# The experts' up and gate projections with stationary weights: a transposed product straight from TensorE

## The chip, the cores and the metric

The kernel runs on one core of one Trainium2 chip. The metric is the device time of one execution in microseconds (us). The kernel before takes 513.35 us, the median of three runs that lie between 512.5 and 513.96. The profile is of one execution.

## The reference

The input is `x`, 8 images of 16 x 16 pixels with 256 channels in float32, that is 2048 tokens of 256 features. Two stages follow each other. The first normalises each pixel, forms q, k and v, attends along each row and each column of an image with a distance term, projects the sum and adds it to `x`. The change doesn't touch it. The second is a mixture of 8 experts, each token going to its best 2:

```python
scores = jnp.einsum('td,ed->te', xt, gate_w)
probs = jax.nn.softmax(scores, axis=-1)
expert_weights, expert_indices = jax.lax.top_k(probs, TOP_K)          # TOP_K = 2
expert_weights = expert_weights / expert_weights.sum(-1, keepdims=True)
x1 = jax.nn.silu(jnp.einsum('ti,eoi->teo', xt, w1))                   # 256 -> 1024
x3 = jnp.einsum('ti,eoi->teo', xt, w3)                                # 256 -> 1024
expert_outs = jnp.einsum('teo,eio->tei', x1 * x3, w2)                 # 1024 -> 256
sel = jnp.take_along_axis(expert_outs, expert_indices[:, :, None], axis=1)
out = jnp.einsum('tai,ta->ti', sel, expert_weights)
```

Here `xt` are the normalised tokens, `w1` makes the gate projection (through SiLU) and `w3` the up projection, and `w2` brings the product down to 256 features. The result is added to the tokens.

## The kernel before, in words

The kernel is written engine by engine: each engine has its own program in the order in which it runs, and semaphores (`wait_ge`, `then_inc`) tie the programs together. Nothing is reordered by a planner. The first stage runs image by image (`phase1`). Then VectorE, GpSimd and TensorE rank the tokens by expert and fill a table of tiles: each tile is 128 token slots of one expert, and an expert has at least 4 tiles. The bounds of each expert's tiles are read from memory by every engine, and `experts` loops over experts and their tiles with two sets of weights in turn (`par`).

Every number is kept as a sum of a high and a low part (names ending in `_hi` and `_lo`, type F32R), and `mm3` (lines 1057 to 1061) makes a product of three matmuls: high by high, high by low, low by high. Its first pair of operands is the stationary one, which TensorE loads (the profile's PEld rows), its second the moving one, whose columns stream. A matmul of the profile is named by its operands as out<-moving,stationary: `bank<-w_hi,xgT_hi` streams weights past loaded tokens.

One tile of the expert stage goes as follows. GpSimd gathers 128 token rows into `xg` by an indirect DMA (line 568). TensorE transposes them (`tokens`, line 1245), ScalarE copies them as `xgT_hi` (line 702), VectorE takes the rest as `xgT_lo` (line 986). The 1024 hidden features are done in four quarters of 256. For each quarter:

- `up` (line 1251), called once for each half k of the 256 input features, holds the tokens stationary and streams 512 columns of weights, 256 of the gate and 256 of the up projection. The product has tokens as rows and fills one bank of PSUM, `UP[q % 2]`.
- ScalarE applies SiLU to the gate half (`silu`, line 704), VectorE multiplies it with the up half into `hid` (`hidden`, line 989), in SBUF.
- `hidden_t` (line 1260) transposes `hid` on TensorE, two 128x128 blocks into PSUM (`HT`), since the way down needs hidden features on the partitions.
- ScalarE copies the high part (`hidden_hi`, line 709), VectorE subtracts to get the low one (`hidden_lo`, line 994).
- `down` (line 1267) holds these stationary and streams 256 columns of `w2T`, accumulating the tile's result in the bank `Y`.

VectorE weighs the result of a tile (`weighted`, line 999), and GpSimd adds it to the output by an indirect DMA (line 579). In the order of TensorE (`tile`, line 1278) the parts of different quarters and neighbouring tiles are interleaved, so that a product is wanted some matmuls after it was begun: the last quarter's way down is done in the next tile. The first three tiles of an expert also carry the preparation of the next expert's weights: SP loads them (line 418), VectorE transposes them in blocks (line 1017), ScalarE copies the high part (line 683), GpSimd takes the low part (line 387). The weights `w13_hi` and `w13_lo` have input features on the partitions and then the indices k, quarter, projection, 256 features.

At the start and at some waits TensorE runs transposes of the identity that nobody reads (`keep_warm`, line 1067). The gate logits of the routing (`gate`, line 1136) are full float32 matmuls with 8 moving columns.

Of the kernel before, what the change touches and what calls it, by code (L numbers as in the profile page):

```python
# [21 lines left out]
P = 128  # L22
# [7 lines left out]
KC = D // P  # L30
# [9 lines left out]
NQ = 4  # L40
QW = I // NQ
QC = QW // P
# [17 lines left out]
ALU = mybir.AluOpType  # L60
# [36 lines left out]
def build(nc, x, Wq, bq, Wk, bk, Wv, bv, Wo, bo, sigma, gate_w, w1, w2, w3, out):  # L97
# [4 lines left out]
    with ctx:  # L102
        def sb(name, shape, dt=F32, stack=ctx):
            return stack.enter_context(nc.sbuf_tensor(name, shape, dt))

        def sem(name):
            return ctx.enter_context(nc.semaphore(name))

        bank = [ctx.enter_context(nc.psum_tensor(f"bank{n}", [P, 512], F32)) for n in range(8)]
# [17 lines left out]
        xgT_hi = sb("xgT_hi", [P, KC, P], F32R)  # L127
        xgT_lo = sb("xgT_lo", [P, KC, P], F32R)

        w13_hi = [sb("w13_hi0", [P, KC, NQ, 2, QW], F32R)]  # L130
        w13_lo = [sb("w13_lo0", [P, KC, NQ, 2, QW], F32R)]
# [85 lines left out]
        def sbr(name, shape, dt=F32):  # L217
# [39 lines left out]
        w2T_lo.append(sb("w2T_lo1", [P, IC, D], F32R))  # L257
        wT = [sb(f"wT{n}", [P, 512]) for n in range(4)]
        gated = [sb(f"gated{n}", [P, QW]) for n in range(2)]
        hid = [sb(f"hid{n}", [P, QW]) for n in range(2)]  # L260
        hT_hi = [sb(f"hT_hi{n}", [P, QC, P], F32R) for n in range(NQ)]
        hT_lo = [sb(f"hT_lo{n}", [P, QC, P], F32R) for n in range(NQ)]

# [17 lines left out]
        x_in = [sem(f"x_in{n}") for n in range(3)]  # L281
        first_in = [sem(f"first_in{n}") for n in range(3)]
        raw_in = [sem(f"raw_in{n}") for n in range(3)]
        (prep_t, prep_hi, prep_lo, gathered, xg_t, xg_hi, xg_lo, up_mm, silu_ready, hid_ready, hid_t, hT_hi_ready,
         hT_lo_ready, down_mm, y_ready, scattered) = map(sem, (
             "prep_t", "prep_hi", "prep_lo", "gathered", "xg_t", "xg_hi", "xg_lo", "up_mm", "silu_ready", "hid_ready",
             "hid_t", "hT_hi_ready", "hT_lo_ready", "down_mm", "y_ready", "scattered"))
        waited_apart, lane_no_ready, last_rstd = map(sem, ("waited_apart", "lane_no_ready", "last_rstd"))
        onehots_first = sem("onehots_first")
        vo_ready = sem("vo_ready")  # L290
# [6 lines left out]

        FT, RK, TB = bank[0:4], PT, S

        UP, HT, Y, XG = bank[0:2], bank[2:4], bank[4], bank[5]  # L300

        def apart(eng):

# [295 lines left out]
        def _(act):  # L599
# [94 lines left out]
            for h in range(0, K * TT, TABLE_STEP):  # L694
                n = slice(h, h + TABLE_STEP)
# [11 lines left out]
                nc.scalar.activation(gated[q % 2][:], UP[q % 2][:, 0:QW], ACT.Silu).then_inc(silu_ready, 1)  # L707

            def hidden_hi(j, q):
                act.wait_ge(hid_t, j * NQ + q + 3)  # L710
                nc.scalar.activation(hT_hi[q][:], HT[q % 2][:, 0:QW].rearrange("p (c t) -> p c t", c=QC),  # L711
                                     ACT.Copy).then_inc(hT_hi_ready, 1)

            def tile(j, e, par, nth=None, first=False, more=False):
                units = iter(units_of(nth, e, more))

                def unit():
                    for n, u in units:
                        prep_hi_unit(n, u, 1 - par, wT)
                        break  # L720

                silu(j, 0)
                unit()
                unit()
                silu(j, 1)
                hidden_hi(j, 0)
                silu(j, 2)
                unit()
                hidden_hi(j, 1)
                hidden_hi(j, 2)  # L730
                silu(j, 3)
                tokens_hi(j + 1)
                hidden_hi(j, 3)
                unit()
# [6 lines left out]
        def _(dve):  # L741
# [212 lines left out]
            for h in range(0, K * TT, TABLE_STEP):  # L954
                n = slice(h, h + TABLE_STEP)
# [32 lines left out]

            def hidden(j, q):
                dve.wait_ge(silu_ready, j * NQ + q + 1)  # L990
                dve.wait_ge(hid_t, j * NQ + q + 1)
                nc.vector.tensor_tensor(hid[q % 2][:], UP[q % 2][:, QW:2 * QW], gated[q % 2][:], ALU.mult).then_inc(hid_ready, 1)  # L992

            def hidden_lo(j, q):
                dve.wait_ge(hT_hi_ready, j * NQ + q + 1)
                nc.vector.tensor_tensor(hT_lo[q][:], HT[q % 2][:, 0:QW].rearrange("p (c t) -> p c t", c=QC),  # L996
                                        hT_hi[q][:].bitcast(F32), ALU.subtract).then_inc(hT_lo_ready, 1)

            def weighted(nth):

                dve.wait_ge(down_mm, nth)
                dve.wait_ge(scattered, nth * 16)
                nc.vector.tensor_scalar(y_sb[:], Y[:, 0:D], slot_gate[:, bass.ds(nth - 1, 1)], None, ALU.mult).then_inc(y_ready, 1)  # L1003
# [15 lines left out]
            def tile(j, e, par, nth=None, first=False, more=False):  # L1019
                units = iter(units_of(nth, e, more))  # L1020

                def unit():
                    for n, u in units:
                        prep_unit(n, u, e + 1)
                        break

                unit()
                unit()
                hidden(j, 0)
                if not first:  # L1030
                    weighted(j)
                unit()
                hidden(j, 1)
                hidden_lo(j, 0)
                hidden(j, 2)
                unit()
                hidden_lo(j, 1)
                hidden_lo(j, 2)
                hidden(j, 3)
                tokens_lo(j + 1)  # L1040
                hidden_lo(j, 3)
# [7 lines left out]
        def _(pe):  # L1049
            def transpose(ps, src, n=P):  # L1050

                return nc.tensor.transpose(ps, src, ident[0:n, 0:n])  # L1052

            def mm(ps, lhsT, rhs, start, stop):
                return nc.tensor.matmul(ps, lhsT, rhs, start=start, stop=stop)  # L1055

            def mm3(ps, lhs, rhs, start, stop):

                mm(ps, lhs[0], rhs[0], start, False)
                mm(ps, lhs[0], rhs[1], False, False)  # L1060
                return mm(ps, lhs[1], rhs[0], False, stop)
# [3 lines left out]
            ends = [(c == 0, c == KC - 1) for c in range(KC)]  # L1065
# [8 lines left out]
            for dc in range(KC):  # L1074
                cols = slice(dc * P, (dc + 1) * P)
                for ec in range(KC):
                    ins = mm(bank[2][:, dc * D:(dc + 1) * D], wq_sb[:, ec, cols], wk_sb[:, ec, :], *ends[ec])
            ins.then_inc(setup_mm, 1)
            pe.wait_ge(wo_in, 16)
            for ec in range(KC):  # L1080
                for fc in range(KC):
                    ins = transpose(bank[0][:, ec * D + fc * P:ec * D + (fc + 1) * P], wo_sb[:, fc, ec:D:KC])
            ins.then_inc(setup_t, 1)
            pe.wait_ge(gate_in, 16)
            for c in range(KC):
                ins = transpose(bank[1][:, c * E:(c + 1) * E], gate_sb[:, c * P:(c + 1) * P], E)
            ins.then_inc(setup_t, 1)
            pe.wait_ge(v_in, 16 * 3)
            for dc in range(KC):
                for ec in range(KC):  # L1090
                    ins = mm(bank[3][:, dc:dc + 1], wk_sb[:, ec, dc * P:(dc + 1) * P], bq_col[:, ec:ec + 1], *ends[ec])
# [13 lines left out]
            for dc in range(KC):  # L1105
                cols = slice(dc * P, (dc + 1) * P)
                for ec in range(KC):
                    mm(bank[4 + dc][:, 0:D], wv_sb[:, ec, cols], woT[:, ec, :], *ends[ec])
                for ec in range(KC):
                    ins = mm(bank[4 + dc][:, D:D + 1], wq_sb[:, ec, cols], bk_col[:, ec:ec + 1], *ends[ec])  # L1110
# [4 lines left out]
            for ec in range(KC):  # L1115
                ins = mm(bank[6][:, D:D + 1], bq_bc[:, ec, :], bk_col[:, ec:ec + 1], *ends[ec])
# [115 lines left out]
            for n in range(K * TT):  # L1232
                if n % TABLE_STEP == 0:
# [3 lines left out]
                ins = mm(TB[:, 0:ENTRY * TCOLS], lanes1h[:, :, n], tiles1h[:, :, :, n].rearrange("p a l -> p (a l)"),  # L1237
                         n == 0, n == K * TT - 1)
# [1 line left out]
            keep_warm(WARM_ROWS)  # L1240


            pe.sem_inc(hid_t, 2)

            def tokens(j):
                pe.wait_ge(gathered, j * 16 + 16)
                for k in range(KC):
                    ins = transpose(XG[:, k * P:(k + 1) * P], xg[:, k:D:KC])
                ins.then_inc(xg_t, 1)

            def up(j, q, k, par):

                if k == 0:
                    pe.wait_ge(hid_ready, j * NQ + q + 1)
                w = [t[par][:, k, q, :, :].rearrange("p a w -> p (a w)") for t in (w13_hi, w13_lo)]
                ins = mm3(UP[q % 2][:], (xgT_hi[:, k, :], xgT_lo[:, k, :]), w, *ends[k])
                if k == KC - 1:
                    ins.then_inc(up_mm, 1)

            def hidden_t(j, q):  # L1260
                pe.wait_ge(hid_ready, j * NQ + q + 3)
                pe.wait_ge(hT_lo_ready, j * NQ + q + 1)
                for c in range(QC):
                    ins = transpose(HT[q % 2][:, c * P:(c + 1) * P], hid[q % 2][:, c * P:(c + 1) * P])
                ins.then_inc(hid_t, 1)

            def down(j, q, par):
                if q == 0:
# [9 lines left out]
            def tile(j, e, par, nth=None, first=False, more=False):  # L1278

                if nth == 0:  # L1280
                    pe.wait_ge(prep_lo, (e + 1) * UNITS)
                pe.wait_ge(xg_lo, j + 1)
                up(j, 0, 0, par)
                up(j, 0, 1, par)
                if not first:
                    down(j - 1, NQ - 1, 1 - par if nth == 0 else par)
                up(j, 1, 0, par)
                up(j, 1, 1, par)
                hidden_t(j, 0)
                up(j, 2, 0, par)  # L1290
                up(j, 2, 1, par)
                hidden_t(j, 1)
                down(j, 0, par)
                up(j, 3, 0, par)
                hidden_t(j, 2)
                up(j, 3, 1, par)
                tokens(j + 1)
                down(j, 1, par)
                down(j, 2, par)
                hidden_t(j, 3)  # L1300

            tokens(0)
            keep_warm(WARM_SPLIT)
# [26 lines left out]
```

## Time and profile before

| what | value |
|---|---|
| median of three runs | 513.35 us |
| the profiled execution, first to last instruction (its span) | 512.3 us |
| instructions | 10123 |
| TensorE matmul busy | 466.8 us (91%), 2841 |
| TensorE weight loads busy | 403.6 us (79%), 2842 |
| VectorE busy | 302.7 us (59%), 791 |
| ScalarE busy | 212.5 us (41%), 564 |
| GpSimd busy | 285.2 us (56%), 327 |
| mean granted TensorE clock | 0.939 |
| expert stage, first projection to last transpose | 149.35 to 497.97 us |

The span leaves out what lies around the instructions; the median of the timed runs is 1.05 us above it. Records of matmuls overlap, and their ends are modelled by the profile. What a matmul costs in a row of matmuls is therefore the distance from its start to the start of the next, read in the timeline. Shares of busy time are averages over stages with different limits.

### The profile page before, as it was taken

How to read it: one execution, taken by the hardware profiler on the slowest of the kernel's cores; microseconds unless marked ns; L12 is line 12 of the kernel's file. 1: busy time of each engine (PE TensorE's matmuls, PEld its weight loads, DVE VectorE, ACT ScalarE, POOL GpSimd, SP SyncE). 2: the span in 40 equal slices, each digit the busy share in tenths (PEclk: the TensorE clock that was granted, in tenths of full speed). 3: DMA queues.
4: the chain of work that ended last, by engine and by line, in shares of the span. 5: the costliest groups of instructions: out<-in, count | busy, mean ns of one | idle time of the engine just before them, and what ended most of it. 6: DMA issues, size and time to landing. Idle time of an engine off the chain costs nothing.

```text
span 512.3 us, 10123 instructions
## 1 busy us (share of the span) xinstructions
PE 466.8 (91%) x2841; PEld 403.6 (79%) x2842; DVE 302.7 (59%) x791; ACT 212.5 (41%) x564; POOL 285.2 (56%) x327
## 2 busy tenths in 40 slices
PE   5987999853999999999999999999999999999990
PEld 4987889842288888888887888888788888888880
DVE  2698999679356556646645654565565466444440
ACT  1234646523115535535534453454454345423330
POOL 6176675533235847847853884477587357732321
PEclk9798999875579999999999999999999999999995
DMA  7701111149005836836731782285286211111210
GB/s 230 294 1 44 63 61 61 63 98 190 0 22 99 164 58 104 157 70 103 150 78 20 126 168 40 47 147 127 37 150 130 41 20 20 32 29 32 31 20 10
DMA packets 81288, 42.75 MB, mean 83 GB/s; under 512 B 60809, under 2 KB 79121, under 8 KB 81009
## 3 DMA queue, kind: packets, MB, share of 16 engines
q1 hardware_dynamic: 73728, 32.64, 29.2%
q0 software_dynamic: 7088, 9.84, 11.0%
q8 instruction: 9, 0.15, 0.1%
q14 instruction: 15, 0.11, 0.1%
q10 hardware_dynamic: 448, 0.01, 0.1%
HBM read 33.30 MB, written 9.18 MB: 83 GB/s over the span
## 4 chain that ended last, share of the span: by engine, by line
PE 79%; DVE 10%; issue 3%; ACT 2%; DMA 2%; POOL 0%; SPq 0%; DVEq 0%; POOLq 0%
PE bank L1055 68%; PE bank L1052 11%; DMA wo_sb<-in_L_conv_Wo_dram 2%; DVE s_col L837 1%; ACT p_col L641 1%; DVE s_neg L848 1%; ACT p_row L643 1%; DVE prob L873 1%; DVE st L747 1%; DVE prob L869 1%; DVE s_top L847 1%; DVE pT_lo L817 1%; DVE v_lo L886 1%; DVE qT_lo L880 0%; DVE x_sb L855 0%
## 5 line engine op out<-in xcount | busy, mean ns | idle before, releaser
L1055 PE MATMUL bank<-w_hi,xgT_hi 128*128 128x512 f32 x288 | 122.6, 426 | 4.2 <-issue 4.0
L1055 PE MATMUL bank<-w_hi,xgT_lo 128*128 128x512 f32 x288 | 113.6, 394 | 0.0
L1055 PE MATMUL bank<-w_lo,xgT_hi 128*128 128x512 f32 x288 | 113.6, 394 | 0.0
L992 DVE TENSOR_TENSOR hid<-bank,gated 128x256 f32<-128x256 f32 x144 | 60.1, 418 | 80.0 <-ACT gated L707 79.8
L707 ACT ACTIVATE gated<-bank 128x256 f32<-128x256 f32 x144 | 55.5, 385 | 113.7 <-PE bank L1055 113.4
L996 DVE TENSOR_TENSOR hT_lo<-bank,hT_hi 128x256 fp32r<-128x256 f32 x144 | 59.8, 415 | 67.4 <-ACT hT_hi L711 67.4
L579 POOL DMA_INDIRECT out_dram<-y_sb,scatter_idx x36 | 57.6, 1601 | 74.3 <-DVE y_sb L1003 56.0
L1055 PE MATMUL bank<-w2T_hi,hT_hi 128*128 128x256 f32 x288 | 87.0, 302 | 0.9 <-DVE hT_lo L996 0.9
L711 ACT ACTIVATE hT_hi<-bank 128x256 fp32r<-128x256 f32 x144 | 55.0, 382 | 75.8 <-PE bank L1052 75.8
L387 POOL TENSOR_TENSOR w_lo<-wT,w_hi 128x512 fp32r<-128x512 f32 x56 | 78.2, 1706 | 9.9 <-ACT w_hi L683 9.9
L1055 PE MATMUL bank<-w2T_lo,hT_hi 128*128 128x256 f32 x288 | 81.3, 282 | 0.0
L1055 PE MATMUL bank<-w2T_hi,hT_lo 128*128 128x256 f32 x288 | 81.2, 282 | 0.0
L1055 PEld LDWEIGHTS bank<-w_hi,xgT_lo 128*128 128x128 f32 x288 | 54.1, 188 | 12.6
L1055 PEld LDWEIGHTS bank<-w_hi,xgT_hi 128*128 128x128 f32 x288 | 54.3, 189 | 11.0 <-issue 6.0
L1017 DVE STREAM_TRANSPOSE wT<-raw 128x512 f32<-128x512 f32 x84 | 56.7, 694 | 10.1 <-issue 10.1
L1055 PEld LDWEIGHTS bank<-w_lo,xgT_hi 128*128 128x128 f32 x288 | 54.6, 190 | 4.7
L1055 PEld LDWEIGHTS bank<-w2T_hi,hT_hi 128*128 128x128 f32 x288 | 54.8, 190 | 2.6 <-DVE hT_lo L996 1.2
L1055 PEld LDWEIGHTS bank<-w2T_lo,hT_hi 128*128 128x128 f32 x288 | 54.8, 190 | 1.5
L568 POOL DMA_INDIRECT xg<-normed_tokens,gather_idx x37 | 37.7, 1018 | 31.2 <-POOL gather_idx L565 30.3
L1052 PE MATMUL bank<-ident,hid 128*128 128x128 f32 x288 | 54.8, 272 | 0.0
L1055 PEld LDWEIGHTS bank<-w2T_hi,hT_lo 128*128 128x128 f32 x288 | 54.6, 190 | 0.0
L1052 PEld LDWEIGHTS bank<-ident,hid 128*128 128x128 f32 x288 | 38.9, 140 | 14.8 <-DVE hid L992 0.3
(213 smaller groups left out, 763.4 us busy)
## 6 DMA issues: line engine op xcount, KB each, us to landing
raw<-in_L_ffn_w_dram SPq DMA_DIRECT2D x84, 256.0 KB, 4.9
raw<-in_L_ffn_w_dram SPq DMA_DIRECT2D x3, 1024.0 KB, 13.5
out_dram<-x_sb SPq DMA_DIRECT2D x8, 256.0 KB, 2.1
normed_tokens<-xn SPq DMA_DIRECT2D x8, 256.0 KB, 2.2
x_sb<-in_x_dram SPq DMA_DIRECT2D x2, 512.0 KB, 7.0
x_sb<-in_x_dram SPq DMA_DIRECT2D x1, 1024.0 KB, 11.3
xg<-normed_tokens,gather_idx POOLq DMA_INDIRECT x37, 2.8
out_dram<-y_sb,scatter_idx POOLq DMA_INDIRECT x36, 3.9
```

Of the source, the lines that this page charges most:

```text
L387: ns.tensor_tensor(prep_dst(u, w13_lo[par], w2T_lo[par]), prep_src(u, banks), prep_dst(u, w13_hi[par], w2T_hi[par]).bitcast(F32), ALU.subt ...
L568: pool.indirect_dma_start(out=xg[:], out_offset=None, in_=xn2_dram, in_offset=bass.IndirectOffsetOnAxis(ap=gather_idx[:, 0:1], axis=0)).th ...
L579: pool.indirect_dma_start(out=out, out_offset=bass.IndirectOffsetOnAxis(ap=scatter_idx[:, 0:1], axis=0), in_=y_sb[:], in_offset=None, comp ...
L641: nc.scalar.activation(p_col[:, m, :], s_col[:, m, :], ACT.Exp, bias=s_neg[:, m, 1:2], accum_out=p_sum[:, m, 1:2])
L643: last = nc.scalar.activation(p_row[:, m, :], s_row[:, m, :], ACT.Exp, bias=s_neg[:, m, 0:1], accum_out=p_sum[:, m, 0:1])
L707: nc.scalar.activation(gated[q % 2][:], UP[q % 2][:, 0:QW], ACT.Silu).then_inc(silu_ready, 1)
L711: nc.scalar.activation(hT_hi[q][:], HT[q % 2][:, 0:QW].rearrange("p (c t) -> p c t", c=QC), ACT.Copy).then_inc(hT_hi_ready, 1)
L992: nc.vector.tensor_tensor(hid[q % 2][:], UP[q % 2][:, QW:2 * QW], gated[q % 2][:], ALU.mult).then_inc(hid_ready, 1)
L996: nc.vector.tensor_tensor(hT_lo[q][:], HT[q % 2][:, 0:QW].rearrange("p (c t) -> p c t", c=QC), hT_hi[q][:].bitcast(F32), ALU.subtract).the ...
L1017: nc.vector.transpose(dst, src).then_inc(prep_t, 1)
L1052: return nc.tensor.transpose(ps, src, ident[0:n, 0:n])
L1055: return nc.tensor.matmul(ps, lhsT, rhs, start=start, stop=stop)
```

## The change

The stationary and the moving operand of the up and gate projections change places: 128 columns of weights are held, and the 128 tokens stream. The product then has hidden features as rows, which is the form that the way down needs. So `hidden_t`, its semaphore `hid_t` and the SBUF tile `hid` go; VectorE writes the product of gate and up into PSUM (`HID`, the banks that `HT` had), and `hidden_hi` and `hidden_lo` read it from there. Each of the two projections of a quarter has two blocks of 128 hidden features, each with its own 128 columns of the bank. On ScalarE and VectorE the high and low parts of quarters 0 and 1 are taken one or two steps earlier in the order. `hidden_hi` waits for the product instead of the transpose, and `hidden` waits until the low part of the quarter before last has been taken from the same bank. The order of `tile` on TensorE stays but for the transposes that leave it.

```diff
-        hid = [sb(f"hid{n}", [P, QW]) for n in range(2)]
-        UP, HT, Y, XG = bank[0:2], bank[2:4], bank[4], bank[5]
+        UP, HID, Y, XG = bank[0:2], bank[2:4], bank[4], bank[5]
             def hidden_hi(j, q):
-                act.wait_ge(hid_t, j * NQ + q + 3)
-                nc.scalar.activation(hT_hi[q][:], HT[q % 2][:, 0:QW].rearrange("p (c t) -> p c t", c=QC),
+                act.wait_ge(hid_ready, j * NQ + q + 3)
+                nc.scalar.activation(hT_hi[q][:], HID[q % 2][:, 0:QW].rearrange("p (c t) -> p c t", c=QC),
                                      ACT.Copy).then_inc(hT_hi_ready, 1)
                 silu(j, 0)
                 unit()
+                hidden_hi(j, 0)
                 unit()
                 silu(j, 1)
-                hidden_hi(j, 0)
+                hidden_hi(j, 1)
                 silu(j, 2)
                 unit()
-                hidden_hi(j, 1)
                 hidden_hi(j, 2)
                 silu(j, 3)
             def hidden(j, q):
                 dve.wait_ge(silu_ready, j * NQ + q + 1)
-                dve.wait_ge(hid_t, j * NQ + q + 1)
-                nc.vector.tensor_tensor(hid[q % 2][:], UP[q % 2][:, QW:2 * QW], gated[q % 2][:], ALU.mult).then_inc(hid_ready, 1)
+                dve.wait_ge(hT_lo_ready, j * NQ + q + 1)
+                nc.vector.tensor_tensor(HID[q % 2][:, 0:QW], UP[q % 2][:, QW:2 * QW], gated[q % 2][:], ALU.mult).then_inc(hid_ready, 1)
                 hidden(j, 0)
                 if not first:
                     weighted(j)
+                hidden_lo(j, 0)
                 unit()
                 hidden(j, 1)
-                hidden_lo(j, 0)
+                hidden_lo(j, 1)
                 hidden(j, 2)
                 unit()
-                hidden_lo(j, 1)
                 hidden_lo(j, 2)
-            def up(j, q, k, par):
-                if k == 0:
-                    pe.wait_ge(hid_ready, j * NQ + q + 1)
-                w = [t[par][:, k, q, :, :].rearrange("p a w -> p (a w)") for t in (w13_hi, w13_lo)]
-                ins = mm3(UP[q % 2][:], (xgT_hi[:, k, :], xgT_lo[:, k, :]), w, *ends[k])
-                if k == KC - 1:
-                    ins.then_inc(up_mm, 1)
-            def hidden_t(j, q):
-                pe.wait_ge(hid_ready, j * NQ + q + 3)
-                pe.wait_ge(hT_lo_ready, j * NQ + q + 1)
-                for c in range(QC):
-                    ins = transpose(HT[q % 2][:, c * P:(c + 1) * P], hid[q % 2][:, c * P:(c + 1) * P])
-                ins.then_inc(hid_t, 1)
+            def up(j, q, par):
+                pe.wait_ge(hid_ready, j * NQ + q + 1)
+                for a in range(2):
+                    for c in range(QC):
+                        cols = slice(c * P, (c + 1) * P)
+                        for k in range(KC):
+                            ins = mm3(UP[q % 2][:, a * QW + c * P:a * QW + (c + 1) * P],
+                                      (w13_hi[par][:, k, q, a, cols], w13_lo[par][:, k, q, a, cols]),
+                                      (xgT_hi[:, k, :], xgT_lo[:, k, :]), *ends[k])
+                ins.then_inc(up_mm, 1)
                 pe.wait_ge(xg_lo, j + 1)
-                up(j, 0, 0, par)
-                up(j, 0, 1, par)
+                up(j, 0, par)
                 if not first:
                     down(j - 1, NQ - 1, 1 - par if nth == 0 else par)
-                up(j, 1, 0, par)
-                up(j, 1, 1, par)
-                hidden_t(j, 0)
-                up(j, 2, 0, par)
-                up(j, 2, 1, par)
-                hidden_t(j, 1)
+                up(j, 1, par)
+                up(j, 2, par)
                 down(j, 0, par)
-                up(j, 3, 0, par)
-                hidden_t(j, 2)
-                up(j, 3, 1, par)
+                up(j, 3, par)
                 tokens(j + 1)
                 down(j, 1, par)
                 down(j, 2, par)
-                hidden_t(j, 3)
```

## Rows read from the trace of the kernel before

**Rows 1.** The page: busy time, share and count of each engine; granted clock in tenths.

```profile
PE 466.8 (91%) x2841; PEld 403.6 (79%) x2842; DVE 302.7 (59%) x791; ACT 212.5 (41%) x564; POOL 285.2 (56%) x327
...
PEclk9798999875579999999999999999999999999995
```

**Rows 2.** The page: the chain that ended last, shares by line.

```profile
PE bank L1055 68%; PE bank L1052 11%; DMA wo_sb<-in_L_conv_Wo_dram 2%; DVE s_col L837 1%; ACT p_col L641 1%; DVE s_neg L848 1%; ACT p_row L643 1%; DVE prob L873 1%; DVE st L747 1%; DVE prob L869 1%; DVE s_top L847 1%; DVE pT_lo L817 1%; DVE v_lo L886 1%; DVE qT_lo L880 0%; DVE x_sb L855 0%
```

**Rows 3.** Waits of TensorE: line <- releaser: us in total, times, longest.

```profile
PE bank L1055 <- issue: 4.0, 7, 0.9
```

**Rows 4.** Stretch view of the expert stage: us; busy by engine; clock; DMA.

```profile
149.35:497.97 348.62, 344.58 (x2081) 299.91 (x2082) 190.94 (x442) 157.33 (x407) 211.32 (x226) 1.00 0.44 81
```

**Rows 5.** TensorE's groups by line and shape: busy, mean ns, idle before.

```profile
L1055 PE MATMUL bank<-w_hi,xgT_hi 128*128 128x512 f32 x288 | 122.6, 426 | 4.2 <-issue 4.0
...
L1055 PE MATMUL bank<-w2T_hi,hT_hi 128*128 128x256 f32 x288 | 87.0, 302 | 0.9 <-DVE hT_lo L996 0.9
...
L1052 PE MATMUL bank<-ident,hid 128*128 128x128 f32 x288 | 54.8, 272 | 0.0
```

**Rows 6.** Timeline of TensorE over a tile: start, us, instruction.

```profile
331.22 0.40 PE L1055 MATMUL bank<-w_hi,xgT_lo 128*128 128x512 f32 x1
331.45 0.39 PE L1052 MATMUL bank<-ident,xg 128*128 128x128 f32 x2
331.60 0.36 PE L1055 MATMUL bank<-w2T_hi,hT_hi 128*128 128x256 f32 x1
331.80 0.28 PE L1055 MATMUL bank<-w2T_lo,hT_hi 128*128 128x256 f32 x1
...
332.98 0.28 PE L1055 MATMUL bank<-w2T_hi,hT_lo 128*128 128x256 f32 x1
333.10 0.38 PE L1052 MATMUL bank<-ident,hid 128*128 128x128 f32 x2
333.24 0.48 PE L1055 MATMUL bank<-w_hi,xgT_hi 128*128 128x512 f32 x1
333.55 0.40 PE L1055 MATMUL bank<-w_lo,xgT_hi 128*128 128x512 f32 x1
...
334.71 0.28 PE L1055 MATMUL bank<-w2T_hi,hT_hi 128*128 128x256 f32 x1
...
341.12 0.36 PE L1055 MATMUL bank<-w2T_hi,hT_hi 128*128 128x256 f32 x1
```

**Rows 7.** Timeline of weight loads and matmuls at the gate logits.

```profile
52.13 0.98 PEld L1055 LDWEIGHTS bank<-gateT,xn2T 128*128 128x128 f32 x8
53.10 0.20 PEld L1052 LDWEIGHTS bank<-ident,prob 128*128 128x128 f32 x2
...
52.25 0.95 PE L1055 MATMUL bank<-gateT,xn2T 128*128 128x8 f32 x8
```

**Rows 8.** Timeline of TensorE, transposes ahead of the expert stage.

```profile
146.30 1.80 PE L1052 MATMUL bank<-ident 128*128 128x128 f32 x15
147.94 0.40 PE L1052 MATMUL bank<-ident,xg 128*128 128x128 f32 x2
```

**Rows 9.** Timelines of ScalarE and VectorE after a tile's last projection.

```profile
331.65 0.39 ACT L707 ACTIVATE gated<-bank 128x256 f32<-128x256 f32 x1 [0.31 <-PE bank L1055]
331.93 0.38 ACT L702 ACTIVATE xgT_hi<-bank 128x256 fp32r<-128x256 f32 x1
...
332.07 0.42 DVE L992 TENSOR_TENSOR hid<-bank,gated 128x256 f32<-128x256 f32 x1 [0.28 <-ACT gated L707]
332.41 0.41 DVE L986 TENSOR_TENSOR xgT_lo<-bank,xgT_hi 128x256 fp32r<-128x256 f32 x1
```

**Rows 10.** Timeline of TensorE, full-precision products of the setup.

```profile
5.43 3.75 PE L1055 MATMUL bank<-wk_sb,wq_sb 128*128 128x256 f32 x8 [0.72 <-DMA wk_sb<-in_L_conv_Wk_dram]
```

**Rows 11.** Stretch view of transposes ahead of the expert stage; columns as above.

```profile
142.00:143.00 1.00, 1.00 (x6) 0.91 (x5) 0.63 (x3) 0.00 (x0) 0.00 (x0) 0.50 0.00 0
...
146.00:147.00 1.00, 1.00 (x11) 1.00 (x10) 0.25 (x1) 0.00 (x0) 0.00 (x0) 0.98 0.43 131
```

More of the change, by code:

```diff
@@ L283, in build @@
         raw_in = [sem(f"raw_in{n}") for n in range(3)]
-        (prep_t, prep_hi, prep_lo, gathered, xg_t, xg_hi, xg_lo, up_mm, silu_ready, hid_ready, hid_t, hT_hi_ready,
+        (prep_t, prep_hi, prep_lo, gathered, xg_t, xg_hi, xg_lo, up_mm, silu_ready, hid_ready, hT_hi_ready,
          hT_lo_ready, down_mm, y_ready, scattered) = map(sem, (
              "prep_t", "prep_hi", "prep_lo", "gathered", "xg_t", "xg_hi", "xg_lo", "up_mm", "silu_ready", "hid_ready",
-             "hid_t", "hT_hi_ready", "hT_lo_ready", "down_mm", "y_ready", "scattered"))
+             "hT_hi_ready", "hT_lo_ready", "down_mm", "y_ready", "scattered"))
         waited_apart, lane_no_ready, last_rstd = map(sem, ("waited_apart", "lane_no_ready", "last_rstd"))
@@ L990, in hidden @@
                 dve.wait_ge(silu_ready, j * NQ + q + 1)
-                dve.wait_ge(hid_t, j * NQ + q + 1)
-                nc.vector.tensor_tensor(hid[q % 2][:], UP[q % 2][:, QW:2 * QW], gated[q % 2][:], ALU.mult).then_inc(hid_ready, 1)
+                dve.wait_ge(hT_lo_ready, j * NQ + q + 1)
+                nc.vector.tensor_tensor(HID[q % 2][:, 0:QW], UP[q % 2][:, QW:2 * QW], gated[q % 2][:], ALU.mult).then_inc(hid_ready, 1)
             def hidden_lo(j, q):
                 dve.wait_ge(hT_hi_ready, j * NQ + q + 1)
-                nc.vector.tensor_tensor(hT_lo[q][:], HT[q % 2][:, 0:QW].rearrange("p (c t) -> p c t", c=QC),
+                nc.vector.tensor_tensor(hT_lo[q][:], HID[q % 2][:, 0:QW].rearrange("p (c t) -> p c t", c=QC),
                                         hT_hi[q][:].bitcast(F32), ALU.subtract).then_inc(hT_lo_ready, 1)
@@ L1240, in _ @@
             keep_warm(WARM_ROWS)
-            pe.sem_inc(hid_t, 2)
             def tokens(j):
```

## The prediction

> **What bounds the kernel now.** I read the page's busy shares first: TensorE works 91% of the span, its weight loads 79%, and the granted clock stands at full speed from the second third on [rows 1]. The chain of waits comes next: 68% of the span hangs on the line of `mm3` [rows 2], so the end is set by TensorE itself and hardly by what it waits for; on that line its longest sum of waits inside the expert loop is 4.0 us of "issue" in 7 places, the seven changes of expert [rows 3]. The stretch view then shows the expert stage: 348.62 us of the 512.3, TensorE busy for 344.58 of them at clock 1.00, VectorE for 190.94, ScalarE for 157.33, GpSimd for 211.32 [rows 4]. A group with 8 instructions a tile counts 288, so there are 36 tiles [rows 5]. Durations in that view (426 ns for 512 columns, 302 for 256) overlap and can't be summed; what can be summed is the distance from start to start, and that is what the timeline is for [rows 6]:
> - 128x512, the projections: 333.55 to 334.71 over five, 0.232 us each.
> - 128x256, the way down: 331.80 to 332.98 over ten, 0.118 us each.
> - a pair of transposes: the pair follows the matmul of 332.98 by 0.118; the matmul after it has a record longer by 0.08, and counted back from its follower (333.55 - 0.232) it really starts at 333.318. So 0.22 for the pair.
>
> A tile is 24 x 0.232 + 24 x 0.118 + 5 x 0.22 = 5.57 + 2.83 + 1.10 = 9.50; the timeline has 331.60 to 341.12, 9.52. TensorE's stream is the tile, with no gap. The question is thus only what the new stream costs, start to start.
>
> **The change, part by part.**
>
> *Removed: the transposes.* Four pairs a tile at 0.22, 0.88 us. Over 36 tiles 31.7 us, all on the path.
>
> *The projections.* A quarter had 2 (k) x 3 (high and low parts) = 6 matmuls of 512 columns. It gets 2 (gate, up) x 2 (halves of 128 outputs) x 2 (k) x 3 = 24 of 128 columns. The columns that stream are the same, 3072 a quarter, but every matmul has its weight load (the page has 2841 matmuls and 2842 loads [rows 1], though in `mm3` two matmuls in a row share their stationary operand: the second loads it again). A tile goes from 24 to 96 such pairs, and the loads in all from 58 to 122.
>
> What does a pair of one 128-column load and one narrow matmul cost? Before has no F32R matmul of 128 columns. The nearest rows:
> - The gate logits: 8 matmuls of only 8 columns, with 128x128 loads, take 52.13 to 53.10, 0.121 us each [rows 7]. Next to nothing streams, so this is a price of the load.
> - Transposes of 128 columns in a long row at full clock: 146.30 to 147.94 over 15, 0.109 each [rows 8].
> - The way down, same types and same stage: 0.118 with 256 columns [rows 6].
>
> A load records 0.19 us but loads start 0.11 to 0.12 apart whatever streams beside them, 8, 128 or 256 columns. I read this as a floor: streaming hides behind the load up to some 256 columns, and from there the columns show (0.232 at 512). Narrowing from 512 to 128 columns falls below that floor. The price lies between 0.109 and 0.121; I take the middle, 0.115, since no one of the three is the same instruction.
>
> 96 x 0.115 = 11.04 us a tile where 5.57 stood: +5.47. Less the transposes' 0.88: +4.59 a tile, a tile of 14.11 us. Over 36 tiles +165 us. By 0.109 it is 10.46, +4.01, +144 us; by 0.121 it is 11.62, +5.17, +186 us.
>
> The Trainium skill speaks of such a pair too ("TensorE: Matmul & The Clock Gate", section "Back-to-back issue gap"): in a steady stream of load and matmul it gives some 81 ns at 128 columns and 131 ns at 512. By 81 ns the projections would be 7.78 us a tile, +1.33 after the transposes' saving, and the time near 561 us. The same sentence's 131 ns for 512 columns is not what stands here, 232 ns [rows 6], so I give its other figure little weight.
>
> *The element-wise part.* The numbers of instructions on ScalarE and VectorE stay; `hidden` writes PSUM instead of SBUF, which no row of before prices. It is off the path: VectorE has 348.62 - 190.94 = 158 us of room in the stage [rows 4], and 165 more come. The tightest place is the next tile's tokens, because SiLU of quarter 3, `hidden` and `tokens_lo` stand in one queue before them. The last projection starts at 331.22 and its SiLU at 331.65; `hid` follows at 332.07 and `xgT_lo` runs from 332.41, 1.17 us after SiLU's start to its end [rows 6, 9]. After the change the last projection's result comes about 0.3 after its start (a 256-column record is 0.28 [rows 6]), so the tokens are ready 1.5 us after it. TensorE spends 0.115 on that matmul, 0.22 on the tokens' transposes and 12 x 0.118 on two parts of the way down: 1.75 us. It doesn't wait, by 0.25. Were the PSUM write twice as long (+0.42), 0.17 x 36 = 6 us would show; could it be shorter, nothing is gained, as TensorE sets the end.
>
> *Waits moved.* `hidden_hi(0)` goes ahead of a preparation unit and of SiLU of quarter 1 on ScalarE, and waits for VectorE's product; `hidden_lo(0)` stands behind `weighted`, which waits for the previous tile's last part of the way down. Quarter 0's result is wanted only after `up(1)` and `up(2)`, 2 x 24 x 0.115 = 5.5 us later, and these links are each about 0.4 us long [rows 9], so nothing is late. TensorE loses the waits of `hidden_t` and gets none. Gathers, scatters, weight DMAs and GpSimd's preparation are issued as before and have half as long again to finish. What lies before and after the expert stage keeps its 163.7 us.
>
> *Sum.* 512.3 + 165 = 677 us of span for the profiled execution. The median of the runs shown is 1.05 above the span: 678.5 us.
>
> **The rivals.**
> 1. *Loads hidden altogether* (the case on the other side). If the loads of a stationary matrix run beside streaming however short it is, a pair costs its columns: 0.232/4 = 0.058, the projections stay at 5.57 a tile and the transposes' 31.7 us are pure gain: 482 us. It turns at a pair price of (5.57 + 0.88)/96 = 0.067 us; below it the kernel gets faster. For it: loads do overlap the previous matmul's record. Against it: the gate rows, which stream 8 columns and still take 0.121 [rows 7].
> 2. *A lower floor than the rows show*, because with 128 columns of F32R nothing else holds the load back, say the middle of 0.067 and 0.109, 0.088: 8.45 a tile, +2.0, 585 us. Against it: all three kinds of row lie at 0.109 or more. The Trainium skill's 81 ns, weighed above, would be of this kind. That a repeated stationary matrix isn't loaded again belongs here: 64 loads at 0.115 and 32 matmuls at 0.058 make 9.22 a tile, +2.77, 613 us; the count of loads speaks against it [rows 1].
> 3. *Narrow F32R streams slower.* Below 256 columns the trace has no F32R matmul at all, so a slower rate per column there can't be excluded. Its upper price is that of the full-precision setup products, 3.75 us for 8 records of 256 columns, 0.469 each [rows 10], 0.234 for half as many columns: 22.5 a tile, +16.0, 1090 us. For it: only that the case is unseen.
> 4. *TensorE's sequencer or its clock can't keep up.* 244 loads and matmuls a tile instead of 116; long rows at 0.109 last only a few microseconds before. At 0.13 a pair a tile is 12.48, +6.03, 730 us. Half the clock would double the whole stage, 36 x 14.11 more, 1190 us; but a stretch that holds only 128-column transposes went from clock 0.50 to 0.98 [rows 11], so a stream of that kind doesn't lose it. A stall at each turn of the loop as long as those at the changes of expert now, 4.0/7 = 0.57 us [rows 3], would add 29 x 0.57 = 17 us and stays inside my range.
>
> **How the numbers follow.** The load floor, 0.109 to 0.121: 80%, 657 to 700 us, forecast 678. Rival 1 5%, rival 2 6%, rival 3 4%, rival 4 5%. For 8 in 10 I take 645 to 720: a little under the lowest row (0.105 a pair gives 644) and the highest row with the loop stall on top (717). A difference under 0.3% can't be told from none in this kernel. Faster is rival 1 alone, 0.05; a price just at the turning point, out of rival 2, makes same 0.01; slower 0.94.
>
> **What would show it.** In the new profile, loads number 2842 + 36 x 64 = 5146; the projections' matmuls start 0.11 to 0.12 us apart with records near 0.27; the share of weight loads rises above that of before, and TensorE still has no waits in the expert loop; a tile is about 14.1 us and the stretch 514 us. A distance of 0.06 means rival 1, near 0.09 rival 2, over 0.2 rival 3; a distance of 0.115 inside a quarter with gaps between quarters would say that I mis-sized the chain of quarter 3. The prediction is wrong if the floor is not the load's.

## The result, and the profile after

The changed kernel takes 662.4 us, the median of four runs (662.26 to 662.94), against 513.49 us for the kernel before: 1.291 times as long, 95% interval 1.289 to 1.294. The profiled execution has a span of 660.5 us where before had 512.3, 148.2 more.

The page after: busy time by engine, the granted clock, and the chain by line (its first entries are what counts).

```profile
PE 619.4 (94%) x5145; PEld 601.4 (91%) x5146; DVE 309.6 (47%) x791; ACT 218.9 (33%) x564; POOL 286.1 (43%) x327
...
PEclk7889996559999999999999999999999999999997
...
PE bank L1054 79%; PE bank L1051 4%; DMA wo_sb<-in_L_conv_Wo_dram 1%; DVE s_col L836 1%; DVE st L746 1%; DVE prob L872 1%; DVE s_top L846 1%; DVE prob L868 1%; DVE x_sb L854 1%; ACT p_col L640 0%; DVE qT_lo L879 0%; DVE pT_lo L816 0%; DVE v_lo L885 0%; ACT p_row L642 0%; DVE s_row L839 0%
```

These answer to [rows 1, 2]. The loads number 5146, 64 more in each of 36 tiles, and it is their row that moved: 79% to 91% of the span. The line of `mm3` (now 1054) holds 79% of the chain instead of 68%, and the transposes' line falls from 11% to 4%. The clock of the expert stage is unchanged.

The expert stage from its first projection (stretch view; us, then busy time of TensorE, its loads, VectorE, ScalarE, GpSimd, then clock, DMA share, GB/s):

```profile
149.24:647.00 497.76, 497.76 (x4386) 497.76 (x4386) 197.96 (x443) 164.36 (x408) 212.09 (x226) 1.00 0.33 57
```

Against [rows 4] the stage is 149 us longer, at the same clock, and VectorE, ScalarE and GpSimd do the same work in it to within about 7 us. TensorE is busy in every microsecond; before had 4 us of gaps.

Two of the costliest groups after, with the idle time before each at the end of the row (the first of the three products of `mm3`, then VectorE's product, now into PSUM):

```profile
L1054 PE MATMUL bank<-xgT_hi,w_hi 128*128 128x128 f32 x1152 | 311.0, 270 | 0.1
...
L991 DVE TENSOR_TENSOR bank<-bank,gated 128x256 f32<-128x256 f32 x144 | 62.3, 433 | 257.6 <-ACT gated L706 257.6
```

Beside the first row of [rows 5], 288 matmuls have become 1152, and the 4.2 us of idle time before them, nearly all "issue", are 0.1.

TensorE's timeline over one tile (start, duration, instruction), to be read beside [rows 6]:

```profile
332.04 0.27 PE L1054 MATMUL bank<-xgT_lo,w_hi 128*128 128x128 f32 x1
...
337.17 0.28 PE L1054 MATMUL bank<-xgT_hi,w_lo 128*128 128x128 f32 x1
337.29 0.33 PE L1054 MATMUL bank<-w2T_hi,hT_hi 128*128 128x256 f32 x1
...
340.57 0.28 PE L1054 MATMUL bank<-xgT_hi,w_lo 128*128 128x128 f32 x1
340.69 0.47 PE L1051 MATMUL bank<-ident,xg 128*128 128x128 f32 x2
340.91 0.36 PE L1054 MATMUL bank<-w2T_hi,hT_hi 128*128 128x256 f32 x1
341.11 0.28 PE L1054 MATMUL bank<-w2T_lo,hT_hi 128*128 128x256 f32 x1
...
351.14 0.33 PE L1054 MATMUL bank<-w2T_hi,hT_hi 128*128 128x256 f32 x1
```

From 332.04 to 337.17 lie 46 steps: 0.1115 us each. The tokens' pair takes from 340.69 to 341.11 less 0.118, 0.30. The tile, from 337.29 to 351.14, is 13.85 us, and 96 x 0.1115 + 24 x 0.118 + 0.30 = 13.84: as before, TensorE's stream is the tile. Thirty-six tiles are 36 x (13.85 - 9.52) = 155.9 us longer. From this go 6 us at the changes of expert, which before lost and after does not, and about 1 us at the end, where before TensorE waited 0.9 us for the last quarter [rows 5].

The loss at a change of expert is read in the timeline of before, where a new expert's first tile begins:

```profile
186.61 0.38 PE L1052 MATMUL bank<-ident,hid 128*128 128x128 f32 x2
187.56 0.49 PE L1055 MATMUL bank<-w_hi,xgT_hi 128*128 128x512 f32 x1 [0.57 <-issue]
187.89 0.39 PE L1055 MATMUL bank<-w_lo,xgT_hi 128*128 128x512 f32 x1
```

The pair and one matmul need 0.22 + 0.232 of the 1.28 us from 186.61 to 187.89; 0.83 is lost, 7 times 5.8 us. The 0.57 of idle time in this place is also the mean of the seven, 4.0 / 7 [rows 3].

### The profile page after: what moved, and what is told of

It reads as the page before. It is cut to its first block, busy times and chain, and to the rows that moved or that the text cites. A ratio compares the mean times of both kernels' runs of the same rounds, so it can differ in the third digit from the quotient of the medians.

```text
span 660.5 us, 14550 instructions
## 1 busy us (share of the span) xinstructions
PE 619.4 (94%) x5145; PEld 601.4 (91%) x5146; DVE 309.6 (47%) x791; ACT 218.9 (33%) x564; POOL 286.1 (43%) x327
## 4 chain that ended last, share of the span: by engine, by line
PE 83%; DVE 9%; issue 2%; DMA 1%; ACT 1%; POOL 0%; SPq 0%; DVEq 0%; POOLq 0%
PE bank L1054 79%; PE bank L1051 4%; DMA wo_sb<-in_L_conv_Wo_dram 1%; DVE s_col L836 1%; DVE st L746 1%; DVE prob L872 1%; DVE s_top L846 1%; DVE prob L868 1%; DVE x_sb L854 1%; ACT p_col L640 0%; DVE qT_lo L879 0%; DVE pT_lo L816 0%; DVE v_lo L885 0%; ACT p_row L642 0%; DVE s_row L839 0%
## 5 line engine op out<-in xcount | busy, mean ns | idle before, releaser
L1054 PE MATMUL bank<-xgT_hi,w_lo 128*128 128x128 f32 x1152 | 316.7, 275 | 0.0
L1054 PE MATMUL bank<-xgT_lo,w_hi 128*128 128x128 f32 x1152 | 316.5, 275 | 0.0
L1054 PE MATMUL bank<-xgT_hi,w_hi 128*128 128x128 f32 x1152 | 311.0, 270 | 0.1
L1054 PEld LDWEIGHTS bank<-xgT_hi,w_hi 128*128 128x128 f32 x1152 | 221.0, 192 | 0.4 <-issue 0.4
L1054 PEld LDWEIGHTS bank<-xgT_hi,w_lo 128*128 128x128 f32 x1152 | 221.2, 192 | 0.0
L1054 PEld LDWEIGHTS bank<-xgT_lo,w_hi 128*128 128x128 f32 x1152 | 221.1, 192 | 0.0
L991 DVE TENSOR_TENSOR bank<-bank,gated 128x256 f32<-128x256 f32 x144 | 62.3, 433 | 257.6 <-ACT gated L706 257.6
L1016 DVE STREAM_TRANSPOSE wT<-raw 128x512 f32<-128x512 f32 x84 | 56.8, 695 | 10.1 <-issue 10.1
L386 POOL TENSOR_TENSOR w2T_lo<-wT,w2T_hi 128x512 fp32r<-128x512 f32 x28 | 39.5, 1561 | 25.5 <-ACT w2T_hi L682 25.5
L564 POOL COPY gather_idx<-slot_row 128x1 uint32 (+1 forms) x37 | 6.8, 184 | 98.6 <-PE bank L1051 87.8
```

The costliest lines, as they stand in the source:

```text
L386: ns.tensor_tensor(prep_dst(u, w13_lo[par], w2T_lo[par]), prep_src(u, banks), prep_dst(u, w13_hi[par], w2T_hi[par]).bitcast(F32), ALU.subt ...
L564: nc.gpsimd.tensor_copy(gather_idx[:], slot_row[:, bass.ds(j, 1)]).then_inc(gather_idx_set, 1)
L991: nc.vector.tensor_tensor(HID[q % 2][:, 0:QW], UP[q % 2][:, QW:2 * QW], gated[q % 2][:], ALU.mult).then_inc(hid_ready, 1)
L1016: nc.vector.transpose(dst, src).then_inc(prep_t, 1)
```

## The experiments

### Is it the load, or the narrow matmul?

0.1115 us for 128 columns can be a price of the load beside it, or a price of narrow streaming. The first three runs vary the one and the other within the changed kernel, the fourth cuts the matmuls of the kernel before. Each of the four has a single run; the kernel before spreads by less than 1% over all its runs (511.2 to 515.15).

```diff
 # e1_moving64: 64 columns stream
-ins = mm3(UP[q % 2][:, a * QW + c * P:a * QW + (c + 1) * P], (w13_hi[..., cols], w13_lo[..., cols]),
-          (xgT_hi[:, k, :], xgT_lo[:, k, :]), *ends[k])
+ins = mm3(UP[q % 2][:, a * QW + c * P:a * QW + c * P + P // 2], (w13_hi[..., cols], w13_lo[..., cols]),
+          (xgT_hi[:, k, 0:P // 2], xgT_lo[:, k, 0:P // 2]), *ends[k])
 # e2_load64: 64 columns are held
-cols = slice(c * P, (c + 1) * P)
+cols = slice(c * P, c * P + P // 2)          # product in UP[q % 2][0:P // 2, ...]
 # e3_moving256: 256 columns stream          # product in UP[q % 2][:, a * QW:(a + 1) * QW]
-(xgT_hi[:, k, :], xgT_lo[:, k, :])
+(xgT_hi[:].rearrange("p c t -> p (c t)"), xgT_lo[:].rearrange("p c t -> p (c t)"))
 # e4_split, from the kernel before: four matmuls of 128 columns for one of 512, all at the call for k = 1
-ins = mm3(UP[q % 2][:], (xgT_hi[:, k, :], xgT_lo[:, k, :]), w, *ends[k])
+for a in range(2):
+    for c in range(QC):
+        for n in range(KC):
+            ins = mm3(UP[q % 2][:, a * QW + c * P:a * QW + (c + 1) * P], (xgT_hi[:, n, :], xgT_lo[:, n, :]),
+                      (w13_hi[par][:, n, q, a, cols], w13_lo[par][:, n, q, a, cols]), *ends[n])
```

**Half the held columns.** 

> The changed kernel with only 64 weight columns held per matmul in the projections (half of the hidden features are left out); 128 tokens stream as before. Theory 1, the load sets the price, and in proportion to its columns: starts come about 0.06 us apart, now set by the 128 streaming columns, 3456 x 0.05 = 173 us less, 470 to 510 us. Theory 1 with a load whose price is fixed: 662 us. Theory 2, the streaming sets it: 662 us.

Measured: 487.05 us. The timeline of the run with 64 held columns:

```profile
329.88 0.22 PE L1054 MATMUL bank<-xgT_lo,w_hi 128*64 128x128 f32 x1
...
332.63 0.22 PE L1054 MATMUL bank<-xgT_hi,w_lo 128*64 128x128 f32 x1
```

46 steps in 2.75 us, 0.060 each, with the same 128 columns streaming. A slow rate of narrow F32R streaming is excluded as the cause of the 0.1115, and so is a load of fixed price: the price falls with the columns that are held. Whether the 0.060 is the price of the shorter load, this run doesn't tell, since the 128 streaming columns take nearly as long at the rate of [rows 6] (0.232 / 4 = 0.058). The Trainium skill ("TensorE: Matmul & The Clock Gate", section "LDWEIGHTS (loading the stationary operand)") gives a load its columns divided by 1.2 in nanoseconds, 107 for 128 columns; the 0.1115 measured here lies a little above that figure.

**Twice the streaming columns.** 

> The changed kernel with 256 columns streamed past each load in the projections: both halves k of the tokens stand side by side as the moving operand, so that the projection's sums are not those wanted. Theory 1, loads set the price up to some 256 columns: 0.118 us apart as on the way down, 3456 x 0.0065 = 22 us more, 680 to 690 us. Theory 2, a price per column: 0.223 apart, 385 us more, about 1047 us.

Measured: 685.43 us. The timeline of the run with 256 streaming columns:

```profile
331.11 0.28 PE L1054 MATMUL bank<-xgT_hi,w_hi 128*128 128x256 f32 x1
...
333.99 0.40 PE L1051 MATMUL bank<-ident,xg 128*128 128x128 f32 x2
```

24 steps in 2.88, 0.120 each: double the work for 0.0085 us more. Theory 1 gave 680 to 690.

**Half the streaming columns.** 

> The changed kernel with only 64 of the 128 tokens streamed in the projections (the other half of each product is left out); every weight load stays 128x128. Theory 1, the weight load sets the price of a pair whatever streams: starts stay 0.109 to 0.112 us apart and the time stays at 655 to 664 us. Theory 2, narrow F32R matmuls stream slowly (0.1115 us for 128 columns is a price per column, 0.87 ns each): 0.056 us apart, 36 x 96 x 0.056 = 193 us less, about 469 us.

Measured: 959.07 us, far outside both theories. The stretch view and the timeline of this run show why (columns as above):

```profile
149.60:151.30 1.70, 1.70 (x18) 1.70 (x17) 1.29 (x2) 0.00 (x0) 0.52 (x1) 1.00 0.23 55
151.30:153.00 1.70, 1.70 (x17) 1.70 (x16) 0.45 (x2) 1.17 (x4) 0.18 (x1) 0.93 0.06 22
153.00:155.00 2.00, 2.00 (x11) 2.00 (x11) 1.04 (x2) 0.62 (x2) 2.00 (x2) 0.50 0.00 0
...
399.65:403.28 3.63, 3.63 (x18) 3.63 (x19) 0.42 (x1) 0.21 (x1) 0.00 (x0) 0.50 0.00 0
```

```profile
149.73 0.28 PE L1054 MATMUL bank<-xgT_lo,w_hi 128*128 128x64 f32 x1
...
151.18 0.28 PE L1054 MATMUL bank<-xgT_hi,w_lo 128*128 128x64 f32 x1
...
399.65 0.40 PE L1054 MATMUL bank<-xgT_hi,w_hi 128*128 128x64 f32 x1
...
403.28 0.40 PE L1054 MATMUL bank<-xgT_hi,w_lo 128*128 128x64 f32 x1
```

While the clock is 1.00, 13 steps take 1.45 us, 0.1115 each, the price of 128 columns to the nanosecond: theory 1 holds for the pair. But at 153 us the granted clock falls to its lower level (0.50, 1.2 GHz), with TensorE busy without a pause since the stage began. It comes back for a few microseconds at a time (1.00 from 170 to 175 us) and falls again; over the run it is 0.63. Where it is 0.50, from 399.65 us, 17 steps take 3.63 us, 0.2135 each. So the price of a pair nearly doubles with half the clock, and this run lost the clock where the changed kernel kept it; why, no run shows. The theory of the pair was right, the forecast of the run wrong.

**The old places of the operands, cut.** 

> The kernel before, operands in their old places (tokens held, weights streaming) and with its transposes, but each matmul of 512 columns cut into four of 128, each with its own load. Theory 1, only the count of loads matters: 96 x 0.1115 + 24 x 0.118 + 5 x 0.22 = 14.6 us a tile, 36 x 5.1 more than before, 692 to 702 us. Rival: the loss comes from the change of places (weights as the held operand), and cutting alone costs nothing: 513 to 520 us.

Measured: 704.04 us, 2 us over the range of theory 1. TensorE's loads wait 0.2 us for `hid` in each of the 36 tiles, 6.6 us in all, which the sum had left out. The timeline of the cut kernel:

```profile
331.04 0.28 PE L1055 MATMUL bank<-w_hi,xgT_lo 128*128 128x128 f32 x1
...
333.39 0.28 PE L1055 MATMUL bank<-w_hi,xgT_lo 128*128 128x128 f32 x1
```

21 steps in 2.35, 0.112 each: the same price with the tokens held. The change of places adds nothing to the price of a pair; what costs is 96 loads a tile instead of 24.

### What were the transposes worth?

```diff
 # e8_no_transpose, from the changed kernel: the projections of the kernel before
-for a in range(2):
-    for c in range(QC):
-        ...
+for k in range(KC):
+    w = [t[par][:, k, q, :, :].rearrange("p a w -> p (a w)") for t in (w13_hi, w13_lo)]
+    ins = mm3(UP[q % 2][:], (xgT_hi[:, k, :], xgT_lo[:, k, :]), w, *ends[k])
```

> The change without its swap: projections as before (tokens held, 512 columns of weights streaming), all else as in the changed kernel, so that nothing transposes the product and the way down gets it in the wrong form. It prices the four pairs of transposes alone: 4 x 0.22 x 36 = 31.7 us less than before, and with the late wait gone the 6 us at the changes of expert too: 474 to 483 us. If the transposes were hidden anyway: 513 us.

Measured: 485.61 us, 0.946 of before (0.944 to 0.949), 27.5 us less than the 513.15 of before, and 2.6 us above the expected range. Where nothing is late, a tile takes 8.64 us, 0.88 less than the 9.52 of [rows 6], which is the four pairs:

```profile
165.06 0.36 PE L1054 MATMUL bank<-w2T_hi,hT_hi 128*128 128x256 f32 x1
...
173.70 0.36 PE L1054 MATMUL bank<-w2T_hi,hT_hi 128*128 128x256 f32 x1
```

The waits of TensorE's loads in this run name what is late next (us in total, times, longest):

```profile
PEld bank L1051 <- DMA xg<-normed_tokens,gather_idx: 10.9, 13, 1.3
```

With shorter tiles the gather of the next tile's tokens comes late in 13 of 36. 31.7 + 5.8 - 10.9 = 26.6 of the 27.5 us. The prices of the transposes and of the change of expert stand, but part of them can't be had without an earlier gather.

### Where did the loss at a change of expert go?

The changed kernel lost nothing there, and my sum had left the old loss in. A tile of the kernel before ends with `hidden_t(j, 3)`, which waits for a product made late in the tile. The next expert's bounds are read after that wait by TensorE's sequencer, which issues its instructions.

```diff
 # e5_late_wait, from the changed kernel, in down()
     for c in range(QC):
         n = q * QC + c
+        if q == NQ - 2 and c == QC - 1:
+            pe.wait_ge(hid_ready, j * NQ + NQ - 1 + 3)
```

> The changed kernel with one wait more: TensorE waits for quarter 3's product before the last three matmuls of a tile, as the kernel before waited for it ahead of its last transposes. The product is there by then, so TensorE itself isn't held up. In the kernel before, 0.83 us were lost at each of the 7 changes of expert, in the changed one nothing. Theory A, that late wait keeps TensorE's sequencer from reading the next expert's bounds ahead: the loss comes back, 7 x 0.83 = 6 us, 666 to 670 us. Theory B, it is the slower stream that leaves the sequencer its lead: 662.4 us, within 0.7.

Measured: 699.21 us in the profiled execution and 695.57 to 711.83 over four runs, past both theories. Waits of TensorE, then the three longest of the seven places in its timeline and one of the shorter:

```profile
PE bank L1054 <- issue: 5.1, 7, 1.0
```

```profile
204.97 0.32 PE L1054 MATMUL bank<-xgT_hi,w_hi 128*128 128x128 f32 x1 [0.74 <-issue]
...
341.59 0.32 PE L1054 MATMUL bank<-xgT_hi,w_hi 128*128 128x128 f32 x1 [1.01 <-issue]
...
421.39 0.32 PE L1054 MATMUL bank<-xgT_hi,w_hi 128*128 128x128 f32 x1 [0.60 <-issue]
478.17 0.32 PE L1054 MATMUL bank<-xgT_hi,w_hi 128*128 128x128 f32 x1 [0.97 <-issue]
```

The loss is back, in 7 places: theory A. The run without transposes says so from the other side: its stream is as wide as that of before, the late wait is gone, and TensorE has no wait of "issue" in it. But 5.1 us aren't the 36.9 us by which the span (697.4) grew. The stretch view behind the pause of 0.74:

```profile
204.00:206.00 2.00, 1.26 (x11) 1.06 (x11) 0.51 (x2) 0.00 (x0) 1.22 (x2) 1.00 0.14 35
206.00:208.00 2.00, 2.00 (x18) 2.00 (x18) 1.06 (x2) 0.00 (x0) 0.00 (x0) 0.89 0.08 31
208.00:210.00 2.00, 2.00 (x12) 2.00 (x11) 0.79 (x2) 1.79 (x4) 0.00 (x0) 0.50 0.00 0
...
224.00:226.00 2.00, 2.00 (x12) 2.00 (x12) 0.00 (x0) 0.04 (x1) 0.00 (x0) 0.50 1.34 202
226.00:230.00 4.00, 4.00 (x29) 4.00 (x28) 2.49 (x5) 1.63 (x4) 1.43 (x2) 0.74 0.40 59
230.00:235.00 5.00, 5.00 (x47) 5.00 (x46) 1.87 (x4) 2.12 (x5) 2.67 (x4) 1.00 0.09 26
```

After the pause of 0.74 us the clock is at its lower level from 208 us on and stays there until about 227, though TensorE is busy throughout; 20 us at half the pace lose 10. The clock is also below 1.00 after the pauses of 1.01 and 0.97, and not after those of 0.57 to 0.65. Three times 10 us and 5.1 us of pauses make 35 of the 37. A pause of this length doesn't always go with a loss of the clock. The kernel before has pauses as long (the longest 0.9 [rows 3]) and keeps clock 1.00 [rows 4]. The cut kernel streams 128 columns a load as this one does, has 3.5 us of "issue" in the same 7 places, and keeps it too; its timeline and stretch view at its longest pause:

```profile
343.28 0.32 PE L1055 MATMUL bank<-w_hi,xgT_hi 128*128 128x128 f32 x1 [0.79 <-issue]
```

```profile
345.00:350.00 5.00, 5.00 (x47) 5.00 (x47) 2.83 (x5) 1.83 (x5) 1.50 (x2) 1.00 0.00 0
350.00:365.00 15.00, 15.00 (x133) 14.81 (x133) 6.58 (x15) 5.38 (x14) 7.80 (x10) 1.00 0.56 87
```

So a pause of this length in a stream of 128 columns a load need not cost the clock. What sets the three places apart where it did stays open.

Can the kernel before be rid of the loss?

```diff
 # e6_late_transpose, from the kernel before, in TensorE's tile()
     up(j, 0, 0, par)
+    if not first:
+        hidden_t(j - 1, NQ - 1)
     up(j, 0, 1, par)
+    up(j, 1, 0, par)
     if not first:
         down(j - 1, NQ - 1, 1 - par if nth == 0 else par)
-    up(j, 1, 0, par)
     up(j, 1, 1, par)
     ...
-    hidden_t(j, 3)
 # e7_bound_late, from the kernel before: TensorE's experts written out
+    tile(begin, e, e % 2, 0, e == 0, e < E - 1)
+    end = pe.value_load(tile_bound[0:1, e + 1:e + 2], ...)
+    with pe.Fori(begin + 1, end) as j:
+        tile(j, e, e % 2)
+    begin = end
 # e9_bound_inside: as e7, but the bound is read inside that first tile
     up(j, 1, 1, par)
+    if nth == 0:
+        more.append(pe.value_load(tile_bound[0:1, e + 1:e + 2], ...))
     hidden_t(j, 0)
 # e10_product_first: as e9, and in VectorE's first tile of an expert
     unit()
-    unit()
     hidden(j, 0)
     weighted(j)
+    unit()                                    # and ScalarE's second unit behind silu(j, 1)
     unit()
```

> The kernel before, with the last quarter's transposes moved from the end of a tile into the next tile (behind the first half of its first projection) and that quarter's way down one half projection later. Theory A (the late wait at a tile's end costs the 0.83 us at a change of expert): the loss goes, or half of it, since the wait of the way down now stands last, 0.6 us earlier: 507 to 511 us. Theory B: 513.4 us, or more if the moved steps are late.

Measured: 518.67 us, 1.012 of before (1.009 to 1.014). Waits of TensorE in it:

```profile
PE bank L1052 <- DVE hid L992: 7.3, 6, 1.5
...
PE bank L1055 <- issue: 1.1, 3, 0.6
```

The "issue" of 4.0 fell to 1.1, and 7.3 us of waiting for `hid` took its place, in six of the seven changes of expert: VectorE reads its bounds too, behind `hidden_lo(j, 3)`, which the edit made later. The move lost more than it gained.

> The kernel before, with TensorE's loop over experts written out, so that an expert's first tile index comes from the last bound and the next bound is read only after that tile is issued. The transposes and their wait stay at the tile's end. If the 0.83 us at a change of expert are the reading of bounds in the sequencer: 507 to 509 us. If the wait itself, or the loop's branch, costs them: 513.4 us.

Measured: 514.96 us, 1.003 of before (1.002 to 1.005). The time alone would speak for the wait or the branch; the trace speaks for the reading. Of the 4.0 us of "issue" 0.2 in one place is left, though the late wait and the loop are still there. The gain went elsewhere: 3.2 us of waiting for `hid` in 6 places came in, and the reading now stands behind the late wait of an expert's first tile, so that the next tile begins late (0.41 us from the transposes at 197.79 to the matmul at 198.20, against 0.14 from 187.47 to 187.61 at a change of expert).

> The kernel before with TensorE's experts written out and the next bound read in the middle of an expert's first tile, between the second projection and the first transposes, where TensorE's queue is 2.5 us ahead. The stall at the start of an expert (0.83 us x 7) should go. But VectorE reads its own bounds at the same place (an idle 1.50 us in its timeline), then transposes two weight blocks (1.3 us), and only then makes quarter 0's product, so TensorE should wait for that product instead, some 0.5 us at each change: 510 to 513 us. If only TensorE's own reading counted: 507 to 508 us.

Measured: 511.73 us, 0.997 of before (0.995 to 0.999). Waits of TensorE and of VectorE:

```profile
PE bank L1052 <- DVE hid L992: 3.1, 6, 0.8
```

```profile
DVE wT L1017 <- issue: 10.1, 7, 1.8
```

As expected, TensorE's own stall is gone and a wait for `hid` half-way through the tile stands in its place. Ahead of that product VectorE idles, 10.1 us in 7 places; the kernel before has the same row, and I read it as VectorE's own reading of its bounds, which no run moved. This version is faster than both kernels, than the one before by some 1.7 us, 0.3%, with an interval that just leaves out 1.

> The same, and in an expert's first tile VectorE makes quarter 0's product after one weight block instead of two, and ScalarE's second block follows SiLU of quarter 1. If VectorE's late product is what took the gain, 6 us are gained on the kernel before: 507 to 509 us. If the moved weight block delays quarter 1 instead: 511 to 514 us.

Measured: 511.83 us, 0.997 of before (0.996 to 0.999), the low end of the second case and no better than the run before it: the earlier product gained nothing that the later weight block didn't take back. The waits of TensorE's loads for `hid` go from 6.0 us in 7 places to 5.1 in 12: quarter 0's product comes earlier, quarter 1's later. Whether bounds read earlier on VectorE would win what is left of the 5.8 us wasn't tried.

## Why the prediction was right, and where it was off

- *Direction, mechanism and size* held: the load's floor was forecast with 80% at 657 to 700 us, the time is 662.4, at the low end. The floor is shown to be the load's by the run with 64 held columns and by that with 64 streaming ones, and the cut kernel shows that the count of loads costs, and not the change of places.
- *The price of a pair* was 0.1115, not the 0.115 taken; that term was too high by 3456 x 0.0035 = 12 us. The nearest of the three rows was that of the long row of transposes, 0.109. The way down's 0.118 is more than the load: 64 and 128 columns both cost 0.1115, 256 cost 0.120.
- *The transposes' saving*, 31.7 us, is borne out by the run without them: 0.88 us a tile where the gather isn't late.
- *The waits.* "TensorE still has no waits in the expert loop" held. I had counted a stall at each turn of the loop as a danger of 17 us; the step was wrong in its sign. The stalls that were there vanished, because the removal of `hidden_t(j, 3)` took the late wait from the end of a tile. I had listed that wait among what TensorE loses and put its price at nothing: 5.8 us.
- *The tokens' pair* takes 0.30 among narrow matmuls and not 0.22: 36 x 0.08 = 3 us the other way. 678.5 - 12 - 6 + 3 - 1 at the end is 662.5; that it meets 662.4 so closely is in part luck, since the median lies 1.9 us above the span where I took 1.05.
- *The element-wise part* held: the product into PSUM takes 433 ns on average, 15 more than in the page of before, and TensorE never waits for it.
- *The clock.* Rival 4 argued from a stretch of transposes that a stream of this kind doesn't lose the clock. In the changed kernel it doesn't. The argument carried less than I gave it: with half the columns the clock was lost, and in the run with the late wait after three pauses of 0.74 to 1.01 us.
- *Rivals 1 to 3* needed distances of 0.058, 0.088 and over 0.2 at full clock; none occurs. The Trainium skill's 81 ns ("TensorE: Matmul & The Clock Gate", section "Back-to-back issue gap") would have given 561 us; this F32R stream measures 111.5 ns a pair.

## What to carry to other kernels

Count a matmul's weight load as a stream of its own: with 128 held columns it sets a floor of about 0.11 us here, which 512 moving columns hide and 128 do not. So swapping operands to save a transpose of 0.11 us a block loses when it multiplies the loads by four. Choose the places of the operands so that each load serves 256 columns or more; only then compare the transposes. And look at what the last wait of a loop body holds up in the sequencer: here 5.8 us at 7 changes of expert.

## What had not been expected of the hardware

- A stream of 128x128 loads with 64 moving columns lost the full clock with no pause before it, again and again, and averaged 0.63 over the run: 959 us for a kernel that streams less than the changed one.
- In the changed kernel with a late wait the pauses of 0.74, 0.97 and 1.01 us were each followed by some 20 us at clock 0.50, those of 0.57 to 0.65 us were not. In the kernel before (longest pause 0.9 us) and in the cut kernel (0.79 us, 128 columns a load) none was.
- A pair of a 128-column load and 64 moving columns follows the granted clock: 0.1115 us at 1.00, 0.2135 at 0.50.
- Where the next expert's bounds are read VectorE idles for 1.4 us on average (10.1 us in 7 places), and TensorE for 0.4 to 1 us where a late wait stands before the reading.
